# Reordering the start of a local-attention stage and the top-k selection loop inside it

**Profile.** The page is one execution under the profiler, slowest core; times in us unless marked ns, Lnnn a source line. Parts: engine busy times, 40 slices in busy tenths (PEclk is TensorE's granted clock), DMA queues, the critical chain, the costliest instruction groups (busy, mean ns, idle before and its releaser), DMA issues. The chain is left out here.

```text
span 1225.1 us, 17466 instructions
## 1 busy us (share of the span) xinstructions
PE 874.0 (71%) x6267; PEld 435.7 (36%) x6267; DVE 812.2 (66%) x2624; ACT 657.9 (54%) x1025; POOL 252.3 (21%) x138
## 2 busy tenths in 40 slices
PE   3645665766665479999999999996576677461764
PEld 1212232322323223322222226563474555351454
DVE  6789998998988612123110014435697999999897
ACT  6574534454343458889999993223554433330422
POOL 2045645555452000000000000001062222100000
PEclk7878977878778779999999999998878676775688
DMA  5000000000000464020000000000000000000000
GB/s 199 0 1 0 1 1 0 1 1 0 1 1 6 107 116 70 1 29 1 1 2 1 1 1 1 1 1 1 2 1 2 2 2 2 2 1 1 1 10 26
DMA packets 14120, 18.12 MB, mean 15 GB/s; under 512 B 1118, under 2 KB 12830, under 8 KB 13774
## 3 DMA queue, kind: packets, MB, share of 16 engines
q1 hardware_dynamic: 14030, 16.97, 6.0%
HBM read 12.47 MB, written 4.49 MB: 14 GB/s over the span
## 5 line engine op out<-in xcount | busy, mean ns | idle before, releaser
L1077 ACT ACTIVATE arena<-ps 128x1024 f32<-128x1024 f32 (+3 forms) x320 | 262.7, 915 | 33.4 <-PE ps L1126 28.2
L803 POOL TENSOR_TENSOR arena<-arena 128x1024 f32<-128x1024 f32 x64 | 152.0, 2376 | 117.6 <-DVE arena L450 100.9
L450 DVE TENSOR_TENSOR_SCAN arena<-ps,arena 128x512 f32<-128x512 f32 x128 | 155.1, 1253 | 15.5 <-ACT ps L565 15.4
L738 PE MATMUL ps<-arena,pack 128*128 128x512 f32 x256 | 146.9, 702 | 11.2 <-DVE arena L494 8.0
L1126 PE MATMUL ps<-arena 128*32 128x512 f32 (+3 forms) x1280 | 151.2, 545 | 0.0
L1106 PE MATMUL ps<-arena 51*128 51x512 bf16 (+3 forms) x640 | 107.6, 356 | 27.9 <-ACT arena L1077 14.1
L729 PE MATMUL ps<-arena 96*128 96x512 bf16 x128 | 48.3, 465 | 105.6 <-DVE arena L457 93.9
L565 ACT ACTIVATE ps<-arena 128x512 f32<-128x512 f32 x128 | 86.9, 688 | 51.4 <-DVE arena L450 50.5
L959 DVE COPY arena<-ps 128x512 f32<-128x512 f32 x16 | 11.1, 692 | 132.4 <-PE ps L1126 132.4
L738 PEld LDWEIGHTS ps<-arena,pack 128*128 128x128 f32 x256 | 58.3, 230 | 66.2 <-issue 53.9
L1106 PEld LDWEIGHTS ps<-arena 51*128 51x128 bf16 x640 | 28.0, 93 | 148.6 <-ACT arena L1077 126.9
(11 more groups left out here) (295 smaller groups left out, 1699.9 us busy)
## 6 DMA issues: line engine op xcount, KB each, us to landing
arena<-k_parts_dram SPq DMA_DIRECT2D x48, 64.0 KB
arena<-q_parts_dram SPq DMA_DIRECT2D x48, 64.0 KB
pack<-in_pack_dram SPq DMA_DIRECT2D x1, 1600.0 KB, 9.8
q_parts_dram<-arena SPq DMA_DIRECT2D x4, 384.0 KB, 4.1
k_parts_dram<-arena SPq DMA_DIRECT2D x4, 384.0 KB, 10.6
pack<-in_pack_dram SPq DMA_DIRECT2D x1, 1238.5 KB, 12.0
out_dram<-x SPq DMA_DIRECT2D x4, 256.0 KB, 2.3
pack<-in_pack_dram SPq DMA_DIRECT2D x1, 833.5 KB, 4.8
```

The lines of the kernel that those rows point to most:

```text
L450: v.tensor_tensor_scan(states[:, it % 2, hf, :], bank(DECAY_BANK + hf), inflow[:, it % 2, hf * TC:(hf + 1) * TC], first, ALU.mult, ALU.add ...
L738: i = pe.matmul(bank(SUM_BANK + hf), ident, read[:, it % 2, hf * TC:(hf + 1) * TC], start=n == 0, stop=n == NST - 1)
L803: g.tensor_tensor(inflow[:, it % 2, :].rearrange("p (a t) -> p a t", a=2), du[:, :, c * TC:(c + 1) * TC], b_wide[:, it % 2, :].unsqueeze(1 ...
L1077: s.activation(probs[:, k % 4, :, q0:CH], b[:, :, q0:CH], ACT.Exp, scale=HD ** -0.5)\
```

**Old kernel.**

- time, median of 3 runs: 1231.45 us (1228.69 to 1235.19)
- profiled execution: time, span: 1226.91 us, 1225.1 us
- granted TensorE clock, mean: 0.845
- busy: DVE, PE, ACT, POOL: 812.2, 874.0, 657.9, 252.3 us
- 836 to 876 us (start of the stage): DVE, PE busy of 40 us: 17.55, 27.57 us
- 960 to 1100 us (batches in full flow): DVE, PE busy of 140 us: 137.55, 90.46 us
- one `max` L1505, one `match_replace` L1508: 226, 227 ns
- one fold L1491 from 1000 us on: 286 ns

**Task.**

```python
q = relu(einsum('btd,nde->btne', x, encoder_query))
v = relu(einsum('btd,nde->btne', x, encoder_value))
sig = qflat.mean(axis=1) + qflat[:, ::8].mean(axis=1) * 0.5
hidden = gelu(sig @ mn_w1 + mn_b1)
metric = softplus(base_metric + 0.1 * (hidden @ mn_w2 + mn_b2))
for h in range(NH):                                  # 8 heads of 16 channels
    diff = q_h[:, idx, :] - q_h[:, :, None, :]       # idx: the 64 positions up to the query
    dist = sqrt((diff * diff * metric[h]).sum(-1) + 1e-08)
    topd, loc = the 32 smallest of dist
    infl = exp(-topd); infl = infl / (infl.sum(-1) + 1e-08)
    context = einsum('btk,btkd->btd', infl, v_h[topi])
    q_norm = norm(q_h); gate = q_norm > 0.2
    context = context + gate * 0.1 * (q_h / q_norm @ (U[h] @ V[h]))
    outs.append(q_h * context)
return stack(outs) @ decoder
```

**Modification.** The metric's last steps no longer stand behind the query norms on VectorE. The norms are made by TensorE after the first batch's distances, in banks 4 to 7 instead of 0 to 3, and are read by VectorE after the first group of four tiles of batch 0. The first 4 of 16 groups of value projections move in front of the first distances, the other 12 stay behind the second. On ScalarE the square root and exponential of a batch (`closeness`) become a function of their own, and that of batch 1 comes after the value copies. The selection runs through all four rounds of one group of four tiles before the next group; a fold of the next group is issued within the last round, and each `max` of rounds 1 to 3 gets a wait of its own on the removal four steps earlier. GpSimd's scaling of queries is issued as four instructions of two heads.

```diff
         GONE = -3.0e38
+        NORM_BANK = 4
+        FIRST_VALUES = 4
...
                 .then_inc(sem("mn_abs_ready"), 1)
-            v.wait_ge(sem("q_norm_ready"), NCH)
-            v.tensor_scalar(ctx_T[:, :], ps[:, 0:T], 0.01, None, ALU.max).then_inc(sem("q_norm_held"), 1)
-            v.tensor_scalar(heb_T[:, :], ps[:, 0:T], 0.04, 0.1, ALU.is_gt, ALU.mult).then_inc(sem("q_norm_held"), 1)
             v.wait_ge(sem("metric_steps"), 3)
...
                 exact = EXACT if b == 0 else 0
-                for g in range(exact // 4, 4):
+                def fold(g):
                     v.wait_ge(sem("near_copied"), 4 * b + g + 1)
-                    older, newer = (nb[:, 4 * g:4 * g + 4, k:k + BQ] for k in (0, FOLD))
-                    v.tensor_tensor(newer, newer, older, ALU.max).then_inc(sem("folded"), 1)
-                    counts["folded"] += 1
+                    if 4 * g >= exact:
+                        older, newer = (nb[:, 4 * g:4 * g + 4, k:k + BQ] for k in (0, FOLD))
+                        v.tensor_tensor(newer, newer, older, ALU.max).then_inc(sem("folded"), 1)
+                        counts["folded"] += 1
...
-                for rnd in range(4):
-                    for i in range(17):
-                        if i < 16 and rnd == 0 and i % 4 == 0:
-                            v.wait_ge(sem("folded"), counts["folded"] - 3 + i // 4)
-                        if i < 16:
+                fold(0)
+                for g in range(4):
+                    v.wait_ge(sem("folded"), counts["folded"])
+                    removed = [0] * 4
+                    for n in range(17):
+                        rnd, i = n // 4, 4 * g + n % 4
+                        if n < 16:
+                            if rnd > 0:
+                                v.wait_ge(sem("taken"), removed[n % 4])
                             v.max(top8[:, i, :], values(i, rnd)).then_inc(sem("top8_ready"), 1)
-                        if i > 0 and (rnd < 3 or i <= exact):
-                            v.wait_ge(sem("top8_ready"), 64 * b + 16 * rnd + i)
-                            v.match_replace(values(i - 1, 1), top8[:, i - 1, :], values(i - 1, rnd), GONE)\
-                                .then_inc(sem("taken"), 1)
+                        rnd, i = (n - 1) // 4, 4 * g + (n - 1) % 4
+                        if n > 0 and (rnd < 3 or i < exact):
+                            v.wait_ge(sem("top8_ready"), 64 * b + 16 * g + n)
+                            v.match_replace(values(i, 1), top8[:, i, :], values(i, rnd), GONE).then_inc(sem("taken"), 1)
                             counts["taken"] += 1
-                    v.wait_ge(sem("taken"), counts["taken"])
+                            removed[i % 4] = counts["taken"]
+                        if n == 12 and g < 3:
+                            fold(g + 1)
+                    if b == 0 and g == 0:
+                        v.wait_ge(sem("q_norm_ready"), NCH)
+                        norms = ps[:, NORM_BANK * 512:NORM_BANK * 512 + T]
+                        v.tensor_scalar(ctx_T[:, :], norms, 0.01, None, ALU.max).then_inc(sem("q_norm_held"), 1)
+                        v.tensor_scalar(heb_T[:, :], norms, 0.04, 0.1, ALU.is_gt, ALU.mult)\
+                            .then_inc(sem("q_norm_held"), 1)
+                v.wait_ge(sem("taken"), counts["taken"])
                 v.wait_ge(sem("top8_ready"), 64 * (b + 1))
...
                     q = q_T[:, PAD + (b + 2) * BATCH:PAD + (b + 3) * BATCH]
-                    g.tensor_tensor(scaled[:, b % 2, :, :], q.unsqueeze(1).to_broadcast([P, NH1, BATCH]),
-                                    hsel_2m[:, :].unsqueeze(2).to_broadcast([P, NH1, BATCH]), ALU.mult)\
-                        .then_inc(sem("queries_scaled"), 1)
+                    for k in range(0, NH1, 2):
+                        g.tensor_tensor(scaled[:, b % 2, k:k + 2, :], q.unsqueeze(1).to_broadcast([P, 2, BATCH]),
+                                        hsel_2m[:, k:k + 2].unsqueeze(2).to_broadcast([P, 2, BATCH]), ALU.mult)\
+                            .then_inc(sem("queries_scaled"), 1)
                 g.wait_ge(sem("sums_ready"), b + 1)
...
                 s.activation(q_T[:, PAD + c * CH:PAD + (c + 1) * CH], bank(c), ACT.Relu).then_inc(sem("q_cols"), 1)
+            def copy_values(groups):
+                for g in groups:
+                    s.wait_ge(sem("v_made"), g + 1)
+                    s.activation(v_win[0:WK, 4 * g:4 * g + 4, :].rearrange("p a b -> p (a b)"),
+                                 bank(6 + g % 2)[0:WK, :], ACT.Relu).then_inc(sem("v_copied"), 1)
...
             s.activation(small[:, 2:3], small[:, 1:2], ACT.Ln, bias=1.0).then_inc(sem("metric_steps"), 1)
+            copy_values(range(FIRST_VALUES // 2))
             s.wait_ge(sem("metric_ready"), 2)
...
                              hsel_m[:, k:k + 1].to_broadcast([P, WK]), ACT.Copy).then_inc(sem("norm_weights_made"), 1)
+            copy_values(range(FIRST_VALUES // 2, FIRST_VALUES))
             s.wait_ge(sem("eps8_ready"), 1)
-            def copy_values(groups):
-                for g in groups:
-                    s.wait_ge(sem("v_made"), g + 1)
-                    s.activation(v_win[0:WK, 4 * g:4 * g + 4, :].rearrange("p a b -> p (a b)"),
-                                 bank(6 + g % 2)[0:WK, :], ACT.Relu).then_inc(sem("v_copied"), 1)
...
                                  bank(g % 2, 4 * WK), ACT.Relu, scale=-1.0).then_inc(sem("gaps_copied"), 1)
+            def closeness(b):
                 o = weight[b % 2][:, :, :].rearrange("p a b -> p (a b)")
...
             copy_near(0)
+            closeness(0)
             s.wait_ge(sem("q_norm_held"), 2)
...
             copy_near(1)
-            copy_values(range(NB // 4))
+            copy_values(range(FIRST_VALUES, NB // 4))
+            closeness(1)
...
                     copy_near(b + 2)
+                    closeness(b + 2)
...
                 .then_inc(sem("metric_products"), 1)
-            for c in range(NCH):
-                pe.wait_ge(sem("q_squared"), c + 1)
-                pe.wait_ge(sem("q_cols"), c + 1)
-                pe.matmul(bank(c), w("hblk"), q_sq[:, PAD + c * CH:PAD + (c + 1) * CH], start=True, stop=True)\
-                    .then_inc(sem("q_norm_ready"), 1)
             pe.wait_ge(sem("hT_padded"), 1)
...
-            pe.wait_ge(sem("q_norm_held"), 2)
+            values(range(FIRST_VALUES))
             pe.wait_ge(sem("band_ready"), 1)
...
                 else:
-                    pe.wait_ge(sem("queries_scaled"), b - 1)
+                    pe.wait_ge(sem("queries_scaled"), NH1 // 2 * (b - 1))
                 for g in range(4):
...
             distances(0)
+            pe.wait_ge(sem("v_copied"), FIRST_VALUES)
+            for c in range(NCH):
+                pe.matmul(bank(NORM_BANK + c), w("hblk"), q_sq[:, PAD + c * CH:PAD + (c + 1) * CH], start=True, stop=True)\
+                    .then_inc(sem("q_norm_ready"), 1)
             distances(1)
-            pe.wait_ge(sem("hT_padded"), 1)
-            values(range(NB // 4))
+            pe.wait_ge(sem("q_norm_held"), 2)
+            values(range(FIRST_VALUES, NB // 4))
             pe.wait_ge(sem("heb_in_ready"), 1)
```

**Effect.** The kernel now needs 1.5% less time.

The changed kernel takes 1211.20 us (median of 4 runs, 1207.15 to 1215.56) against 1230.07 us of the kernel before (median of 4 runs, one more than in the first table): a ratio of 0.9845, 95% interval 0.9808 to 0.9882. The profiled execution has a span of 1205.4 us (before: 1225.1 us).

The account below looks back on a forecast made before the run. The prediction took VectorE to bound the stage, busy 137.55 of 140 us. Waits 13, held-up folds 5 and round ends 2 us summed to 20 us, so 1211.5 us, range 1203 to 1222 us.

Parts of the forecast that it names:

- 13 us of waits: VectorE's waits, nearly all ahead of 980 us: net gain of about 13 us from starting the metric and batch 0 earlier.
- 5 us of folds held up by GpSimd: VectorE's folds: only each batch's first still caught by GpSimd, about 7 us won, less 2 us beside the Hebbian products.
- 2 us at round ends: VectorE's selection: a round's end costs about 0.15 us, and two of four ends per batch go, 2 us.
- Metric before norms: Start of the stage on VectorE: the metric comes first, so the first distances start some 7 us earlier.
- The wait for the norms: Batch 0 on VectorE: norms now follow the distances on TensorE, so about 5 us of waiting after the first group.
- the one for the first distances: Batch 0 on VectorE: about 3 us of waiting expected for the first distances.
- 7 us from held-up folds and round ends: VectorE's selection: 5 us from folds less held up by GpSimd plus 2 us from fewer round ends.
- The rest of the wait for distances: Batch 2: the other 8 us of waiting for copied distances goes, as earlier values and Hebbian products free TensorE in time.
- The sum: Whole stage: 13 + 5 + 2 = 20 us won, giving 1211.5 us.
- The way to slower: Wait before each `max` breaks overlap with the removal: 0.15 us x 384, 58 us, about 1270 us; slower given 0.04.

**Why the prediction was right in its number and only half in its reasons.**

The main cause: the reordered start lets a loop of TensorE and ScalarE (contexts of a batch, distances of the batch after next, 27 us a round) begin earlier, and this loop, more than VectorE's work, set when VectorE could go on in batch 3. Counted from the start of the stage (VectorE's cast of the band), the first contexts moved from 86.8 to 69.1 us, the first decoded product's use from 163.7 to 145.7 us, and the end by 19.9 us. The selection by groups, alone on the kernel before, brought 5.0 us of this; norms, metric, values and scaling together brought the other 14.9 us. (Counted from the point where VectorE has summed the queries, ahead of all that the change touches, the end came 18.4 us earlier, 4.2 and 14.2 us.) Put back alone on the changed kernel, the selection cost 6.4 us in such a trace and 2.8 us by the medians (1213.96 against 1211.20 us). Where the first contexts start, the end follows: with the value projections put back alone, which moves no instruction of VectorE, the contexts started 11.1 us later and the end came 10.2 us later; with the query norms put back alone, 8.8 and 8.6 us; with both put back and the scaling in one part, 16.2 and 14.9 us.

In the kernel before, the loop and VectorE were nearly level. VectorE waited 8.3 us for the distances of batch 2, TensorE then waited 1.9 us for the weights of batch 2, and the decoder product (L1749) ended at 999.0 us, 1.5 us before VectorE began on it:

```profile
972.62 0.98 PE L1771 MATMUL ps<-pack 128*96 128x128 f32 x4 [1.93 <-POOL pack L1576]
...
997.86 1.16 PE L1749 MATMUL ps<-pack,hn 128*128 128x128 f32 x8
...
1000.54 0.69 DVE L1549 TENSOR_TENSOR h<-ps,mod 128x512 f32<-128x512 f32 x1
```

So of what VectorE won by itself ahead of that product, little more than 1.5 us could pass it: with the selection by groups alone VectorE was ready 12.9 us sooner and then waited 9.92 us there.

The forecast of 1211.5 us met 1211.20 us; it was a gain of 20 us, and 18.9 us were measured. It added up idle and held-up time of VectorE: 13 us of waits, 5 us of folds held up by GpSimd, and 2 us at round ends. It took VectorE for the bound of the whole stage.

- *Metric before norms: the first distances about 7 us earlier.* Right: counted from the start of the stage they began at 17.6 instead of 26.0 us, 8.3 us earlier, of which 1.5 us arose before VectorE had summed the queries and are not the change's. The wait for the norms, estimated at 5 us, was 4.3 us; the one for the first distances, estimated at 3 us, was 1.5 us.
- *13 us of waits.* VectorE waited 18.7 us for copied distances and 4.7 us for norms before. After, it waits 1.0 and 1.5 us for distances, 4.3 us for norms and 1.8 us for the metric: 23.4 less 8.6 is 14.8 us. The term holds, and 7.3 us of it, the wait for the distances of batch 2 (8.3 to 1.0 us), is the loop's earlier start.
- *7 us from held-up folds and round ends.* Too small by half: VectorE's busy time, which holds held-up instructions, fell by 13.5 us, from 812.2 to 798.7 us. The selection by groups (spread folds, fewer round ends) is the smaller part of that: with the selection alone put back it was 803.2 us, with the selection by groups alone 808.8 us. How the rest divides between the scaling in four parts and the new times at which GpSimd works is not shown. In batch 1 alone, four folds went from 6.79 us to 0.23, 0.84, 0.32 and 0.30 us. The time from one batch's normalised weights to the next fell from 29.1 to 23.4 us there, and by 3.0 us in batch 3. The masking instructions of batch 0, held up by GpSimd as well (5.7 us before, 3.8 us after), were not in the sum.
- *The rest of the wait for distances goes, since TensorE reaches batch 2 in time.* It did, but the step was followed no further, and one batch later TensorE was late. Batch 2's distances were in time (1.0 us of waiting), but the decoder product that VectorE needs in batch 3 is placed behind 12 us of distances on TensorE, and VectorE waited 10.4 us for it. With the product moved ahead of these distances, the kernel took 1201.84 us against 1211.20 us, and the stage was 10.8 us shorter.
- *The sum.* 14.8 and 13.5 us won and 10.4 us given back are 17.9 us; of the 19.9 us, another 1.6 us is a shorter wait for the query columns, in instructions that the change does not touch (3.7 us before, 2.1 us after). This wait was 3.7 us again with the selection put back alone, so those 1.6 us are a difference of two traces. That the total came out within about 1 us is luck: VectorE won 28.3 us where the forecast had 20, and gave back 10.4 us of which the forecast had nothing.
- *The way to slower: 58 us, if the new wait ahead of each `max` broke its overlap with the removal before it.* It did not happen. VectorE's timeline of the changed kernel, within a group of batch 0:

```profile
875.67 0.23 DVE L1515 MATCH_REPLACE8 pack<-top,pack 128x64 f32<-128x64 f32 x1
875.80 0.24 DVE L1511 MAX8 top<-pack 128x8 f32<-128x64 f32 x1
```

The `max` with the new wait starts 0.13 us after the removal ahead of it, not 0.28 us as at the end of a round before: a wait for something long done cost nothing that the trace shows.

**What to carry to other kernels.**

Before summing what the busiest engine gains, ask of every product that it reads later when the other engines can have it at their own pace: here VectorE was 98% busy in full flow, and yet a loop of two less busy engines had a product ready only 1.5 us before VectorE came for it. When a saving falls short, look for the first new wait on the engine that was made faster, and at what stands ahead of the awaited instruction in its own queue; here moving one call ahead of another returned 10.8 us. Two edits that were each tried alone need not add: 10.2 and 8.6 us put back singly were 14.9 us together. A forecast that is right in its total should still be checked term by term.

**What the runs showed of the hardware.**

*The clock of TensorE at the first distances.* In windows of the kernel before (sums, in the order PE, PEld, DVE, ACT, POOL busy with counts, then the mean granted clock, DMA share, GB/s), TensorE idles, then makes the first group of distances and the next three:

```profile
854.90:862.70 7.80, 0.00 (x0) 0.00 (x0) 7.66 (x17) 1.48 (x8) 0.00 (x0) 0.84 0.00 0
862.80:867.30 4.50, 4.50 (x57) 3.69 (x57) 1.94 (x8) 0.00 (x0) 0.00 (x0) 0.54 0.00 0
867.30:875.00 7.70, 7.70 (x175) 6.63 (x171) 0.58 (x2) 2.61 (x6) 0.00 (x0) 1.00 0.02 4
```

The same windows of the changed kernel, with the value products in place of the idle time:

```profile
848.40:854.60 6.20, 6.20 (x33) 6.18 (x34) 4.04 (x19) 5.34 (x15) 0.00 (x0) 0.56 0.00 0
854.70:857.20 2.50, 2.50 (x59) 2.17 (x56) 1.73 (x7) 0.59 (x1) 0.00 (x0) 1.00 0.00 0
...
934.60:942.20 7.60, 5.55 (x76) 3.56 (x76) 7.51 (x65) 1.78 (x3) 0.00 (x0) 0.50 0.00 0
```

After 7.8 us of idling the first group ran at a granted clock of 0.54, near the lower level of 1.2 GHz, and took 4.5 us; straight behind the values it ran at 1.00, 2.4 GHz, and took 2.6 us. With the value projections alone put back behind the distances, the first group began at the same time after the cast (17.5 against 17.6 us), but behind 5.9 us of idling it took 4.8 us at a granted clock of 0.50, and VectorE's first `max` came 2.0 us later. So work moved in front of the first distances paid for a part of itself. The last row shows the other side: behind its 6.58 us wait for ScalarE, TensorE does the contexts of batch 1 at 0.50. The Trainium skill ("TensorE: Matmul & The Clock Gate", section "What's actually happening") says that the clock has two levels and follows how busy the array has lately been; these windows agree.

*GpSimd and VectorE take turns by whole instructions.* VectorE's masking instructions of batch 0, with GpSimd's scaling of 4.09 us in four parts from 887.57 us on, in the changed kernel:

```profile
887.98 0.75 DVE L1532 SCALAR_TENSOR_TENSOR pack<-pack 128x96 f32<-128x96 f32 x1
...
888.66 1.08 DVE L1532 SCALAR_TENSOR_TENSOR pack<-pack 128x96 f32<-128x96 f32 x1
...
889.68 1.08 DVE L1532 SCALAR_TENSOR_TENSOR pack<-pack 128x96 f32<-128x96 f32 x1
```

One VectorE instruction, which takes 0.25 us when undisturbed (the same line in the kernel before, at 901.05 us), gets through for each part of about 1.0 us; before, one such instruction took 3.65 us (at 897.47 us), held by the whole. A burst of VectorE instructions was thus held about as long by four parts (3.0 us over four masks) as by one (3.4 us on one mask); a lone fold should be held by one part only: batch 1's second fold took 0.84 us beside such parts. The Trainium skill ("SBUF — State Buffer", section "Who interferes with whom") says that a VectorE instruction with two SBUF inputs contends with a GpSimd instruction that reads SBUF, and that the shared port pair is an exclusive lock; these rows agree.
